# Start of a transformer-block kernel: weight loads on a second queue, token tiles 2 to 5 transposed at another place in the order

### Which function is being tuned?

```python
# x: (8, 512, 32, 32) f32; 8 heads of 64; per image 1024 tokens of 512 channels
h = ln_c(x)                                    # over channels, eps 1e-6
q, k, v = (tokens(h) @ W.T + b for W, b in ((Wq, bq), (Wk, bk), (Wv, bv)))
a = softmax(q_h @ k_h.T / 8) @ v_h             # for every head
x = x + image((heads_side_by_side(a) reshaped to (1024, 512)) @ Wo.T + bo)
t = tokens(x)
t = t + ffn(ln_t(t))                           # decodes nibbles, two small 3-layer nets, adds one-hots
return image(t)
```

### What was edited?

SyncE now issues the four blocks of the image one after the other. ScalarE issues the constants, the two halves of the value weights and the weights of heads 0 and 1 on its own queue, ahead of the load of its function table. In TensorE's order three warm-up matmuls stand ahead of T2 and T3 and eight behind them, in place of twelve ahead; T4 and T5 stand ahead of a0 and a1. The orders of the other engines are as before.

```diff
 FRONT = {
-    "tensor": """Z9 T0 T1 Z12 T2 T3 B0 B1 a0 a1 T4 T5 B2 B3 b0 b1 T6 T7 V2 ...
+    "tensor": """Z9 T0 T1 Z3 T2 T3 Z8 B0 B1 T4 T5 a0 a1 B2 B3 b0 b1 T6 T7 V2 ...
...
     def head_weights(h):
-        if h >= 2:
-            sp.wait_ge(S["w_lo"], h if h > 2 else 1)
-        raw = M["raw_q1" if h == 1 else "raw_q0"]
-        sp.dma_start(raw[:, :, :].rearrange("p k n -> p (k n)"), dram["wqk"][h])\
-          .then_inc(S["wqk1_in" if h == 1 else "wqk_in"], 16)
+        sp.wait_ge(S["w_lo"], h if h > 2 else 1)
+        sp.dma_start(M["raw_q0"][:, :, :].rearrange("p k n -> p (k n)"), dram["wqk"][h]).then_inc(S["wqk_in"], 16)
...
-    image(0)
-    sp.dma_start(M["consts"][:, :], dram["consts"]).then_inc(S["consts_in"], 16)
-    sp.dma_start(M["raw_wv"][:, 2:4, :], dram["wv"][:, 2:4, :]).then_inc(S["wv_in0"], 16)
-    image(1)
-    sp.dma_start(M["raw_wv"][:, 0:2, :], dram["wv"][:, 0:2, :]).then_inc(S["wv_in1"], 16)
-    head_weights(0)
-    image(2)
-    head_weights(1)
-    image(3)
+    for j in range(CT):
+        image(j)
     sp.dma_start(M["ffn_raw"][:, :], dram["ffn"]).then_inc(S["ffn_in"], 16)
...
 def scalar_program(act, order, S, dram, M, B):
...
+    act.dma_start(M["consts"][:, :], dram["consts"]).then_inc(S["consts_in"], 16)
+    act.dma_start(M["raw_wv"][:, 2:4, :], dram["wv"][:, 2:4, :]).then_inc(S["wv_in0"], 16)
+    act.dma_start(M["raw_wv"][:, 0:2, :], dram["wv"][:, 0:2, :]).then_inc(S["wv_in1"], 16)
+    for h in range(2):
+        act.dma_start(M[f"raw_q{h}"][:, :, :].rearrange("p k n -> p (k n)"), dram["wqk"][h])\
+           .then_inc(S["wqk1_in" if h else "wqk_in"], 16)
     act.preload_act_table_set("natural_log_exp_and_others")
```

More of the change, by code:

```diff
@@ L201, in _ @@
             def _(act):
-                scalar_program(act, schedule("scalar"), S, M, B)
+                scalar_program(act, schedule("scalar"), S, dram, M, B)
             @block.vector
@@ L221 @@
 FRONT = {
-    "tensor": """Z9 T0 T1 Z12 T2 T3 B0 B1 a0 a1 T4 T5 B2 B3 b0 b1 T6 T7 V2 B4 B5 V3 B6 B7 Q0 V4 Q1 Q2 V5 Q3 P0 P1 V6
+    "tensor": """Z9 T0 T1 Z3 T2 T3 Z8 B0 B1 T4 T5 a0 a1 B2 B3 b0 b1 T6 T7 V2 B4 B5 V3 B6 B7 Q0 V4 Q1 Q2 V5 Q3 P0 P1 V6
         A0 t0 V7 A1 t1 A2 t2""",
@@ L855, in tensor_program, with scalar_program @@
             mm.then_inc(S["b_back"], 1)
-def scalar_program(act, order, S, M, B):
+def scalar_program(act, order, S, dram, M, B):
     XT, XH, OT, OHL, VS, QS, KHL, PR, PH, OB, QK = (M[k] for k in (
```

### What does the profiler show before the change?

One profiled execution on the slowest core, in us unless ns is written; L12 is line 12 of the kernel. 1 busy time (PEld: TensorE's weight loads), 2 busy tenths in 40 slices (PEclk: granted clock), 3 DMA queues, 4 the chain that ended last, 5 costly groups with the idle time before them and its releaser, 6 DMA issues.

```text
span 334.1 us, 4914 instructions; the slowest of 8 cores (331.1 to 334.1 us)
## 1 busy us (share of the span) xinstructions
PE 319.3 (96%) x1695; PEld 258.8 (77%) x1695; DVE 256.3 (77%) x508; ACT 221.2 (66%) x407; POOL 132.8 (40%) x129
## 2 busy tenths in 40 slices
PE   6899999999999999999999999989999999999993
PEld 5687888787878788888888888868788877757582
DVE  1688658978787778878878788898979798879552
ACT  1466436868677786876878768896666575456632
POOL 0323116243743552654554534574654343331200
PEclk9899999999999999999999999999999999999998
DMA  6920043003303224411410434358000000000006
GB/s 158 325 88 31 0 96 95 0 2 94 94 33 94 44 62 119 96 31 35 113 42 1 96 94 126 96 125 224 1 0 2 0 2 0 0 3 0 32 31 190
DMA packets 12313, 22.37 MB, mean 67 GB/s; under 512 B 1280, under 2 KB 3456, under 8 KB 12160
## 3 DMA queue, kind: packets, MB, share of 16 engines
q1 hardware_dynamic: 12288, 22.05, 25.1%
HBM read 9.46 MB, written 2.10 MB: 35 GB/s over the span
## 4 chain that ended last, share of the span: by engine, by line
PE 80%; DVE 10%; ACT 5%; DMA 2%; issue 2%; SPq 0%; ACTq 0%
PE pT L587 14%; PE pJ L559 9%; PE pO L603 8%; PE pO L604 8%; PE pS L577 8%; PE pS L576 8%; PE pJ L637 6%; PE pv L779 4%; PE pq L559 2%; DVE PL L1084 2%; DMA consts<-in_consts 2%; PE pv L730 1%; DVE OT L1068 1%; DVE OT L1067 1%; ACT OB L880 1%
## 5 line engine op out<-in xcount | busy, mean ns | idle before, releaser
L457 POOL TENSOR_SCALAR PR<-PR,rinv 128x1024 f32<-128x1024 f32 x64 | 72.0, 1125 | 113.5 <-DVE rinv L1058 113.5
L1084 DVE TENSOR_TENSOR PL<-pT,PH 128x512 fp32r<-128x512 f32 x128 | 82.2, 684 | 24.0 <-ACT PH L902 23.3
L902 ACT ACTIVATE PH<-pT 128x512 fp32r<-128x512 f32 x128 | 69.6, 596 | 42.2 <-PE pT L587 41.9
L1054 DVE TENSOR_REDUCE nmax<-pS 128x1 f32<-128x1024 f32 x64 | 78.0, 1218 | 11.8 <-PE pS L577 11.4
L871 ACT ACTIVATE PR<-pS,nmax 128x1024 f32<-128x1024 f32 x64 | 71.5, 1118 | 1.6 <-DVE nmax L1054 1.2
L587 PE MATMUL pT<-consts,PR 128*128 128x128 f32 x512 | 67.3, 274 | 2.7 <-DVE PL L1084 2.4
L587 PEld LDWEIGHTS pT<-consts,PR 128*128 128x128 f32 x512 | 58.8, 141 | 13.7 <-issue 4.8
L576 PE MATMUL pS<-KHL,QS 128*128 128x512 f32 x128 | 50.5, 395 | 0.2 <-ACT PR L871 0.2
L577 PE MATMUL pS<-KHL,QS 128*128 128x512 f32 x128 | 50.3, 393 | 0.0
L603 PE MATMUL pO<-PH,VS 128*128 128x512 f32 x120 | 48.7, 406 | 0.5 <-DVE OT L1068 0.5
L604 PE MATMUL pO<-PL,VS 128*128 128x512 f32 x120 | 47.3, 394 | 0.0
(11 more groups left out here) (208 smaller groups left out, 450.1 us busy)
## 6 DMA issues: line engine op xcount, KB each, us to landing
KHL<-HL SPq DMA_DIRECT2D x22, 256.0 KB, 3.6
QS<-HL SPq DMA_DIRECT2D x22, 128.0 KB, 3.0
X<-in_x_tokens SPq DMA_DIRECT2D x4, 512.0 KB, 9.6
raw_q<-in_wqk SPq DMA_DIRECT2D x8, 256.0 KB, 3.6
raw_wv<-in_wv SPq DMA_DIRECT2D x2, 512.0 KB, 8.2
KHL<-KHL SPq DMA_DIRECT2D x2, 512.0 KB, 4.3
raw_image<-in_wo SPq DMA_DIRECT2D x1, 1024.0 KB, 6.5
X<-in_x SPq DMA_DIRECT2D x2, 512.0 KB, 7.6
```

What stands on the lines that cost most here:

```text
L457: pool.tensor_scalar(PR[g % 2][:, :], PR[g % 2][:, :], M["rinv"][:, g:g + 1], 1.0, ALU.mult, ALU.mult)\
L902: act.activation(PH[ck % 2][:, 4 * half:4 * half + 4, (g % 4) * P:(g % 4 + 1) * P], pT[half][:, :].rearrange("p (k n) -> p k n", k=4), ACT ...
L1054: dve.tensor_reduce(nmax[:, g:g + 1], pS[g % 2][:, :], AX.X, ALU.max, negate=True).then_inc(S["a_max"], 1)
L1084: dve.tensor_tensor(PL[ck % 2][:, ks, qs], pT[half][:, :].rearrange("p (k n) -> p k n", k=4), f32(PH[ck % 2][:, ks, qs]), ALU.subtract).th ...
```

### How long did it take before?

| | |
|---|---|
| time, median of 3 runs | 338.86 us (338.48 to 356.04) |
| profiled execution: time / span of its slowest core | 335.88 / 334.1 us |
| spans of the 8 cores | 331.1 to 334.1 us |
| granted TensorE clock, mean of a core | 0.986 to 0.998 |
| TensorE matmul (PE) busy | 319.3 us, 96% |
| VectorE (DVE) / ScalarE (ACT) / GpSimd (POOL) busy | 77% / 66% / 40% |
| the chain that ended last: PE / DVE / ACT / DMA | 80% / 10% / 5% / 2% |
| read from HBM / written | 9.46 / 2.10 MB |

### What happened to the run time?

Change in run time: +1.3%.

The changed kernel takes 343.12 us (median of 6 runs, 341.38 to 343.84), the kernel before, beside it, 338.35 us. The ratio is 1.0126, 95% interval 1.0098 to 1.0154: slower, by about 4.3 us and inside 2% (the medians stand 4.8 us apart). Executions in a second, slower state of the chip, such as one of before at 356.04 us, are left out of every ratio and of the means of spans. So the profiles are read for where the time went, and the ratios for how much.

A forecast was written before the change was run, and what follows sets the result against it. The prediction took the start as bound by load transfer, with TensorE in order behind the loads. Back-transposes 3.3 us later, less 1.15 us of vanished waits, gave +2.1 us: 341.0 us, range 337.6 to 343.8.

The forecast's parts named there:

- the loads at the start are bound by transfer: In the first 20 us, loads are limited by transfer, not issue; from 8 us the DMA engines are fully busy.
- a second queue adds nothing to it: At the start, two load queues add no bytes per second over one.
- the token block which T2 waits for would come later rather than sooner: Second token block, which served tiles 2 and 3 at 11.64 us before, would land at 12 us.
- if they share equally: With equal shares for both queues, two token blocks (1.05 MB) are through at 2.1 MB moved, at 10.5 us.
- The landing: Second token block, through at 10.5 us, was estimated to have landed at 12 us.
- its start: Kernel before: second block served tiles 2 and 3 at 11.64 us, back-transposes started at 12.72 us.
- The second term: Tiles 2 and 3 take from 12 to 13.1 us, eight warm-ups at 0.37 us end at 16.0: back-transposes +3.3 us.
- if the clock fell deeper: TensorE's clock falling below the 0.50 shown would add up to a microsecond.
- The give-back: Waits of 0.34 and 0.81 us before the value matmuls vanish, overlapped by the warm-ups: -1.15 us.
- the shift passes to the end whole: After 16 us TensorE is nearly without gaps, so a shift there should reach the kernel's end whole.
- the sum: Delay of the back-transposes (+3.3 us) and vanished waits (-1.15 us) together: +2.1 us, giving 341.0 us.
- The other side: Second block lands near 9 us, warm-ups end at 13.0; +0.3 - 1.15 gives 338.0 us, not slower.

### Why was the prediction right in direction and short in size?

The prediction was 341.0 us, a small loss inside 2%; measured were 343.12 us against 338.35, ratio 1.0126 (1.0098 to 1.0154). The main cause is the second block of tokens, which the transposes of token tiles 2 and 3 (T2, T3) wait for: T2 starts at 14.3 us on the mean of the cores, before at 10.7. The weights on ScalarE's queue now run beside that block and take most of the bytes, since the two queues are served about packet for packet and a packet of weights (4 or 2 KB) is two to four times one of tokens (1 KB). With the load queues of the change and TensorE's old order the kernel took 341.63 us against 339.03 (1.0071); with the new order and all loads on one queue 339.61 (1.0029); with the new order and the tokens ahead of the weights on one queue 337.65 (0.9947).

Right: that the loads at the start are bound by transfer, that a second queue adds nothing to it (2.48 MB by 12 us on the mean of the cores after, 2.49 before), and that the token block which T2 waits for would come later rather than sooner. The Trainium skill, DMA: Bandwidth & Descriptors, section "Issuing engines are not separate DMA queues", says that loads from several engines run on the same 16 DMA engines and that only the issuing engine's time is saved. The trace agrees: all four token loads were issued by 3.8 us (before: by 6.2), and the second landed at 15.2.

The step that failed is "if they share equally": the second block was to be there when 2.1 MB had moved, at 12 us. It let T2 start at 15.19 us on the slowest core and at 14.3 on the mean of the cores. Near equal was the number of packets and not of bytes: on the slowest core from 6 to 8 us 79 packets for the weights and 64 for the tokens, but 0.29 MB against 0.07, and from 10 to 12 us 164 and 184 packets, but 0.35 MB against 0.19. So when SyncE's queue had moved as many packets as two blocks have (1024), not 2.1 MB but 2.57 to 2.63 MB had moved on the eight cores, 1.53 to 1.60 of them on ScalarE's queue, and it was 12.3 us on their mean, not 10.5. The landing, put at 1.5 us behind that, took 2.0 to the start of T2. With the weights' packets cut to 1 KB the packets stayed one for one (235 and 236 from 10 to 12 us), the bytes became equal, T2 started at 10.0 us and the time was 339.88 us (1.0033). With the same number of loads but packets of 2 and 4 KB T2 started at 12.4 us and the time was 341.25 us (1.0082), so about half of what the small packets gave back is their size, and the rest came with more loads, issued later; both halves are only just clear of the noise. The Trainium skill, DMA: Bandwidth & Descriptors, section "Queues, rings and completion order", says that each DMA engine goes round the queues that have work, a whole packet of descriptors from each in turn. The profile's counts agree, 123 to 123 from 10 to 12 us in that last kernel, if a packet in that sense holds equally many of the profile's packets on either queue, which no run here shows.

The prediction also read its start too late. Its rows came from the one core of before on which T2 did not wait for its block: there the twelve warm-ups took 4.41 us, at a granted clock of 0.50 from 8 to 10 us, and T2 followed them. On the other seven they took 2.87 to 3.09 us and T2 then waited 0.51 to 2.21 us for the block. So T2's start there does not tell when the block landed, and the back-transposes, taken to start at 12.72 us, start at 11.7 on the mean of the cores.

The second term that was too small is the eight warm-ups in series and the slow clock. Tiles 2 and 3 and the warm-ups were to take 4.0 us, with up to one more if the clock fell deeper. On the slowest core they took 5.2 (15.19 to 20.36 us), after TensorE had idled 6.00 us: eight transposes took 1.97 us, 1.04 to 1.10 on every core before, and eight warm-ups 3.76, against 1.99 on the slowest core with the tokens ahead of the weights. The windows of another core (fifth of eight, 10 to 18 us) show the clock:

```profile
core 4: us, PE busy (x) PEld busy (x) DVE busy (x) ACT busy (x) POOL busy (x), PEclk, DMA share, GB/s
10.00:12.00 2.00, 0.00 (x0) 0.00 (x0) 0.00 (x0) 1.86 (x4) 0.50 (x1) 0.50 0.95 264
12.00:14.00 2.00, 0.00 (x0) 0.00 (x0) 0.00 (x0) 0.00 (x0) 1.98 (x2) 0.50 1.03 334
14.00:16.00 2.00, 1.27 (x6) 1.27 (x7) 0.12 (x1) 0.00 (x0) 0.00 (x0) 0.50 1.09 366
16.00:18.00 2.00, 2.00 (x8) 1.73 (x7) 1.85 (x4) 0.00 (x0) 0.00 (x0) 0.50 1.00 330
```

TensorE did nothing from 10 to 14 us, the granted clock was 0.50, the lower of its two levels (1.2 GHz), and it still was while tiles 2 and 3 and the first of the warm-ups ran. So the clock did not fall deeper, it stayed low longer.

The give-back, the two waits before the value matmuls that were to vanish, was near in size for the core that was slowest after (core 3). Its T2 and first back-transposes before:

```profile
11.41 1.09 PE L750 MATMUL pq<-consts,X 128*128 128x128 f32 x8 [1.90 <-DMA X<-in_x_tokens]
12.34 1.04 PE L757 MATMUL pt<-consts,XT 128*128 128x128 f32 x8
```

It is 8.0 us late at the first back-transposes (12.34 to 20.36 us) and 6.8 at those of tile 2 (19.19 to 26.00), so 1.2 against the 1.15 forecast. Part of that is luck: the two waits on this core had been 0.34 and 0.44 us, and where the rest comes from is not shown; the mean of the cores gave back about 2. That the shift passes to the end whole held too: 5.6 us at tile 2 and 5.7 in the mean span, between the two profiled executions. Their difference is larger than that of the medians, as the profiled execution of before was an uncommonly short one (335.88 us, its median 338.35). With the sizes measured on the slowest core, 3.2 us more for the late block and 1.2 for what stands behind it, the sum would be 6.5 us in place of 2.1; the spans of the slowest cores of the two profiles differ by 7.1.

The other side that the prediction named, a second block near 9 us and no loss, did not come with the two queues. Another order of the loads brings it: with the tokens ahead of the weights on one queue T2 started at 9.0 us and the kernel took 337.65 us, 0.5% less than before.

### What carries over to other kernels?

Where a start is bound by transfers, as here, a second queue brings no more bytes (2.48 MB by 12 us against 2.49): it decides whose bytes come first. Loads that matter later should be queued behind the ones that are waited for; so ordered, on one queue, the kernel took 337.65 us in place of 343.12. Put beside them on another queue they came about packet for packet, and rows of 4 KB left rows of 1 KB a fifth of the bytes (0.07 of 0.36 MB from 6 to 8 us). And warm-up matmuls belong where TensorE would wait anyway: with eight of them moved behind the wait, and nothing else but two tiles' transposes moved, the kernel took 339.61 us against 339.03. Behind a late load they add to the wait, and run slower where the clock has fallen in the idle time ahead of them (0.50 from 10 to 18 us on the core shown).

### What was not expected of the hardware?

From 10 to 12 us two queues with work on both were mostly served packet for packet, whatever the sizes: 235 to 236 with packets of 1 KB on both (0.23 and 0.24 MB), 123 to 123 with packets of 4 and 2 KB beside 1 KB (0.39 and 0.12 MB). With these two kernels and the changed one, the counts lie within 5% of each other on 18 of 24 cores; on the other six SyncE's queue had 6 to 33% more packets. Earlier it is less even: from 6 to 8 us two cores of the changed kernel show 64 packets of weights to 19 of tokens, and 62 to 10. So turns by packet are not the whole account, and what sets the early shares stays open.

Splitting the same loads into twice as many, at unchanged packet size, took the ratio to before from 1.0126 to 1.0082, about as much as the intervals leave uncertain. On the slowest core after, the records show a granted clock of 1.00 from 10 to 12 us and on to 22, though its transposes at 15.19 us took 1.97 us as on cores where the records show 0.50; which of its records is off stays open.
